# A block for the preparation of the sparse cross-attention, its first transposed context loaded one stage part earlier, and a new order at both ends of the first self-attention

## The diff under test

In the layer-3 cross-attention, five helper blocks (three transposes, the spread by heads, the head blocks, the bias row, the queries) become one block, `sparse_preparation`. In it TensorE makes the queries first, then the bias row, then four banks of head blocks, which ScalarE copies out; all eight PSUM banks are in use, so no bank is used twice. The buffer for the transposed context moves from the large block to the stage, and batch 0 of it is loaded inside `layernorm`, before the three biases. The first projection of keys then waits for no load.

In the layer-0 self-attention, the doubling of the queries (`qm2 = -2 q`) moves from VectorE to ScalarE with a semaphore of its own. At the last tiles, VectorE normalises tile 5 before it mixes tile 7, and does the tile-7 maximum and subtraction after the two small operations of the tiles 4 and 3; TensorE makes the first half of the turn of tiles 6 and 7 ahead of its waits for the sums and the additions to `x`.

```diff
--- before.py
+++ after.py
@@ -790,7 +790,65 @@
                     dve.wait_ge(x_done, NT + ONE)
 
 
-def topk_cross_attention(c, N, QT, WkT, bk):
+def sparse_preparation(c, W, WvN, WT, bias, bo, QT, N, scale):
+
+    nc = c.nc
+    BANKS = H // 4
+    with ExitStack() as st:
+        spread = c.sb(st, "spread", [128, H, D])
+        cols = c.sb(st, "bias_cols", [128, 128])
+        pt = c.ps(st, "turn", [128, 4, 128])
+        pb = c.ps(st, "bias_ps", [128, 512])
+        pq = c.ps(st, "queries", [128, B * S])
+        pn = c.ps(st, "blocks", [128, BANKS, 512])
+        turned, weights_ready, cols_made = c.sem("turned"), c.sem("weights_ready"), c.sem("cols_made")
+        spread_done, q_made, q_ready = c.sem("spread_done"), c.sem("q_made"), c.sem("q_ready")
+        bias_made, bias_ready = c.sem("bias_made"), c.sem("bias_ready")
+        block_made, block_ready = c.sem("block_made"), c.sem("block_ready")
+
+        with nc.Block() as block:
+            @block.tensor
+            def _(pe):
+                for n in range(3):
+                    last = pe.transpose(pt[:, n, :], W[:, n, :], c.ident[:])
+                last.then_inc(turned, 1)
+                pe.wait_ge(weights_ready, 1 + ONE)
+                for n in range(0, B * S, 512):
+                    last = pe.matmul(pq[:, n:n + 512], WT[:, 0, :], c.xnT[:, n:n + 512], start=True, stop=True)
+                last.then_inc(q_made, 1)
+                pe.wait_ge(cols_made, 1 + ONE)
+                pe.matmul(pb[:, 0:D], cols[:], WT[:, 2, :], start=True, stop=True).then_inc(bias_made, 1)
+                for n in range(BANKS):
+                    pe.wait_ge(spread_done, 4 * n + 4 + ONE)
+                    pe.matmul(pn[:, n, :], WvN[:], spread[:, 4 * n:4 * n + 4, :], start=True, stop=True
+                              ).then_inc(block_made, 1)
+
+            @block.vector
+            def _(dve):
+                dve.tensor_scalar(cols[:], c.ones[:], bias[:, 2:3], None, ALU.mult).then_inc(cols_made, 1)
+                dve.wait_ge(turned, 1 + ONE)
+                dve.tensor_copy(WT[:], pt[:, 0:3, :]).then_inc(weights_ready, 1)
+                dve.wait_ge(weights_ready, 1 + ONE)
+                for h in range(H):
+                    dve.tensor_scalar(spread[:, h, :], WT[:, 2, :], c.headmask[:, h:h + 1], None, ALU.mult
+                                      ).then_inc(spread_done, 1)
+                dve.wait_ge(q_made, 1 + ONE)
+                dve.tensor_scalar(QT[:], pq[:], bias[:, 0:1], scale, ALU.add, ALU.mult).then_inc(q_ready, 1)
+                dve.wait_ge(bias_made, 1 + ONE)
+                dve.tensor_tensor(c.bias_row[:], pb[:, 0:D], bo[:], ALU.add).then_inc(bias_ready, 1)
+                dve.wait_ge(q_ready, 1 + ONE)
+                dve.wait_ge(bias_ready, 1 + ONE)
+
+            @block.scalar
+            def _(act):
+                for n in range(BANKS):
+                    act.wait_ge(block_made, n + 1 + ONE)
+                    act.activation(N[:, 4 * n:4 * n + 4, :], pn[:, n, :].rearrange("p (h d) -> p h d", d=D), ACT.Copy
+                                   ).then_inc(block_ready, 1)
+                act.wait_ge(block_ready, BANKS + ONE)
+
+
+def topk_cross_attention(c, N, QT, WkT, bk, ctxT):
 
     nc = c.nc
     NC = len(KC)
@@ -804,7 +862,6 @@
     PARTS = 4
     PAIR = 2 * TB
     with ExitStack() as st:
-        ctxT = c.sb(st, "ctxT", [128, 2, K])
         ctxN = c.sb(st, "ctxN", [128, 2, NC, D + 4])
         KT = c.sb(st, "KT", [128, 2, K])
         stat = c.sb(st, "stat", [128, 2, H, S])
@@ -881,7 +938,6 @@
                     sp.dma_start(ctxN[0:K - n * 128, j, n, 0:D], c.dram["ctx_1024"][b, n * 128:K, :]
                                  ).then_inc(loaded[j], 16)
 
-                load_turned(0)
                 load(0)
                 load_turned(1)
                 for b in range(1, B):
@@ -903,7 +959,8 @@
 
                 def project(b, n):
                     o, w = KB[n]
-                    pe.wait_ge(turned_loaded[b % 2], 16 * (b // 2 + 1) + ONE)
+                    if b:
+                        pe.wait_ge(turned_loaded[b % 2], 16 * (b // 2 + b % 2) + ONE)
                     if b == 0:
                         keys = psS[:, o:o + w]
                     else:
@@ -1224,22 +1281,18 @@
         QT = c.sb(st, "QT", [128, B * S])
         WT = c.sb(st, "WT", [128, 3, D])
         bias = c.sb(st, "biases", [128, 3])
+        ctxT = c.sb(st, "ctxT", [128, 2, K])
         with ExitStack() as s2:
             W = c.sb(s2, "W", [128, 4, D])
             WvN = c.sb(s2, "WvN", [128, D])
             bo = c.sb(s2, "bo", [128, D])
-            bv_row = c.sb(s2, "bv_row", [128, 128])
             layernorm(c, [(W[:, 0, :], d["L3_xattn_Wq"]), (W[:, 1, :], d["L3_xattn_Wk"]),
                          (W[:, 2, :], d["L3_xattn_Wo"]), (WvN[:], d["L3_xattn_Wv"]),
-                         (bo[:], row_bcast(d["L3_xattn_bo"]))]
+                         (bo[:], row_bcast(d["L3_xattn_bo"])), (ctxT[:, 0, :], c.ctxT[0])]
                      + [(bias[:, n:n + 1], d[f"L3_xattn_{v}"].rearrange("(p a) -> p a", a=1))
                         for n, v in enumerate(("bq", "bk", "bv"))])
-            turn_all(c, [(WT[:, n, :], W[:, n, :]) for n in range(3)])
-            head_blocks(c, s2, WvN[:], WT[:, 2, :], N)
-
-            spread_bias(c, bias[:, 2:3], WT[:, 2, :], bo)
-            project(c, QT, WT[:, 0, :], c.xnT, bias[:, 0:1], 8.0 ** -0.5)
-        topk_cross_attention(c, N, QT, WT[:, 1, :], bias[:, 1:2])
+            sparse_preparation(c, W, WvN, WT, bias, bo, QT, N, 8.0 ** -0.5)
+        topk_cross_attention(c, N, QT, WT[:, 1, :], bias[:, 1:2], ctxT)
 
 
 def spread_bias(c, col, w, bo):
@@ -1324,6 +1377,7 @@
         q_made, k_made, v_made = c.sem("q_made"), c.sem("k_made"), c.sem("v_made")
         rows_ready, neg_ready = c.sem("rows_ready"), c.sem("neg_ready")
         q_ready, qsq_raw, q_forms = c.sem("q_ready"), c.sem("qsq_raw"), c.sem("q_forms")
+        q_doubled = c.sem("q_doubled")
         k_ready, v_ready, v_filled = c.sem("k_ready"), c.sem("v_ready"), c.sem("v_filled")
         pool_order, mask_ready, biased = c.sem("pool_order"), c.sem("mask_ready"), c.sem("x_biased")
         kb_ready, ksq_ready, dots_ready, far_ready = (c.sem(n) for n in ("kb_ready", "ksq_ready", "dots_ready", "far_ready"))
@@ -1422,11 +1476,13 @@
 
                 def far(t, part):
                     if part == 0:
-                        pe.wait_ge(q_forms, 2 * (t // 4) + 2 + ONE)
+                        pe.wait_ge(q_forms, t // 4 + 1 + ONE)
                         if t == 0:
                             pe.wait_ge(rows_ready, 1 + ONE)
                         if t >= 2:
                             pe.wait_ge(inverted, t - 1 + ONE)
+                    if part == 1:
+                        pe.wait_ge(q_doubled, t // 4 + 1 + ONE)
                     if part == 2:
                         pe.wait_ge(ksq_ready, t + 1 + ONE)
                     for b in range(2):
@@ -1475,6 +1531,8 @@
                 for i in range(NT + 4):
                     if i == 2:
                         pe.wait_ge(v_ready, 8 + ONE)
+                    if i - 2 < NT <= i:
+                        turn(i - 2, 0)
                     if i == 4:
                         pe.wait_ge(ot_ready, 1 + ONE)
                     elif i >= 5:
@@ -1484,6 +1542,8 @@
                     if 0 <= i - 4 < NT:
                         output(i - 4)
                     for part in range(3):
+                        if part == 0 and i >= NT:
+                            continue
                         if part == 0 and i + 1 < NT:
                             dots(i + 1)
                         if i + 1 < NT:
@@ -1500,6 +1560,8 @@
                     act.wait_ge(q_made, n + 1 + ONE)
                     act.activation(qT[:, cols], query_bank(n), ACT.Identity, bias=bias[:, 0:1]).then_inc(q_ready, 1)
                     act.activation(qsq[:, cols], query_bank(n), ACT.Square, bias=bias[:, 0:1]).then_inc(qsq_raw, 1)
+                    act.wait_ge(q_ready, n + 1 + ONE)
+                    act.activation(qm2[:, cols], qT[:, cols], ACT.Copy, scale=-2.0).then_inc(q_doubled, 1)
 
                 def values(p):
                     src = psM[:] if p % 2 == 0 else psT[:].rearrange("p a t -> p (a t)")
@@ -1574,8 +1636,6 @@
 
                 def query_forms(n):
                     cols = slice(n * HALF, n * HALF + HALF)
-                    dve.wait_ge(q_ready, n + 1 + ONE)
-                    dve.tensor_scalar(qm2[:, cols], qT[:, cols], -2.0, None, ALU.mult).then_inc(q_forms, 1)
                     dve.wait_ge(qsq_raw, n + 1 + ONE)
                     dve.tensor_scalar(qsq[:, cols], qsq[:, cols], EPS / 8, None, ALU.add).then_inc(q_forms, 1)
 
@@ -1592,14 +1652,16 @@
                         dve.wait_ge(neg_ready, t - 1 + ONE)
                     dve.reduce_max(mx[:, t % 2, :], P[:, t % 3], axis=X).then_inc(max_found, 1)
 
-                def mix_and_shift(t):
```

(14 more changed lines are left out.)

## What the kernel has to compute

```
xn = layernorm(x)                                  # both stages begin so
# layer 0 self-attention, 16 heads of 8, causal
q, k, v = split(xn @ w_qkv + b_qkv)
dot = q k^T (per head);  dist2 = |q|^2 + |k|^2 - 2 q k^T
p = softmax(dot^2 / (dist2 + 1e-6), causal)
x = x + (p @ v) @ w_out + b_out
# layer 3 cross-attention, 16 heads of 8, 1601 context rows, top 32
q = (xn @ Wq + bq) / sqrt(8); k = ctx @ Wk + bk; v = ctx @ Wv + bv
s = q k^T;  p = softmax of s over its 32 largest entries
x = x + (p @ v) @ Wo + bo
```

## Where the time went without the edit

| what | value |
|---|---|
| time, median of 3 runs | 4364.22 us (4359.03 to 4367.62) |
| the profiled execution | 4360.38 us, span 4358.7 us |
| busy: TensorE, VectorE, ScalarE, GpSimd | 80%, 78%, 65%, 23% of the span |
| window 2633.50 to 2657.30 (preparation) | VectorE 8.65 us busy, TensorE 11.19 us at a granted clock of 0.64 |
| window 534.00 to 559.60 (end of the self-attention) | VectorE 10.13 us busy, TensorE 13.09 us at a granted clock of 0.50 |

### Its profile

How to read it: one execution, slowest core, us unless ns; L and a number is a source line. 1 busy time by engine, 2 the same in 40 slices (tenths; PEclk the granted TensorE clock), 3 DMA queues, 4 the chain that set the end, 5 groups by cost and what they waited for, 6 DMA issues and landing times. The chain is left out here.

```text
span 4358.7 us, 70735 instructions
## 1 busy us (share of the span) xinstructions
PE 3495.7 (80%) x25855; PEld 2827.9 (65%) x25855; DVE 3400.7 (78%) x5326; ACT 2819.5 (65%) x4654; POOL 1014.7 (23%) x929
## 2 busy tenths in 40 slices
PE   6445749999999788999999885777777777777788
PEld 3334337999999566999999852555555555555576
DVE  4675877777777624877787656999999999999844
ACT  3112616666666444666666534999999999999832
POOL 0000503111210201211121011434444343443310
PEclk9555869999999889999999987999999999999998
DMA  8743011111110121111110001000000000000000
GB/s 275 107 61 106 4 41 39 39 31 39 39 31 16 24 64 36 39 31 31 39 39 24 22 7 41 16 16 16 31 16 16 16 16 31 16 16 9 1 23 19
DMA packets 186341, 161.29 MB, mean 37 GB/s; under 512 B 7996, under 2 KB 174092, under 8 KB 185996
## 3 DMA queue, kind: packets, MB, share of 16 engines
q1 hardware_dynamic: 182604, 142.83, 12.4%
q10 hardware_dynamic: 3392, 13.93, 0.9%
HBM read 127.36 MB, written 20.20 MB: 34 GB/s over the span
## 5 line engine op out<-in xcount | busy, mean ns | idle before, releaser
L559 PEld LDWEIGHTS psU<-ctxN,ST 128*128 128x128 f32 x6656 | 853.7, 191 | 98.5 <-issue 39.8
L559 PE MATMUL psU<-ctxN,ST 128*128 128x129 f32 x6656 | 868.1, 275 | 20.8 <-issue 20.8
L1169 DVE MAX8 top<-pairs 128x8 f32<-128x801 f32 (+1 forms) x512 | 709.2, 1406 | 8.9
L1134 POOL TENSOR_TENSOR P<-P,EX 128x1601 f32<-128x1601 f32 x128 | 459.6, 3591 | 711.2 <-ACT P L1049 711.2
L645 ACT ACTIVATE ST<-ST 128x512 f32<-128x512 f32 (+1 forms) x832 | 513.1, 625 | 167.2 <-DVE ST L747 163.2
L944 PE MATMUL psU<-ctxN,PT 128*128 128x129 f32 (+1 forms) x3328 | 439.7, 285 | 173.8 <-ACT PT L1057 173.8
L747 DVE TENSOR_TENSOR ST<-ST,psB 128x512 f32<-128x512 f32 (+1 forms) x832 | 556.3, 677 | 3.2 <-PE psB L578 3.2
L733 DVE TENSOR_TENSOR psA<-psA,ST 128x512 f32<-128x512 f32 x640 | 446.6, 698 | 137.2 <-ACT ST L637 69.4
L944 PEld LDWEIGHTS psU<-ctxN,PT 128*128 128x128 f32 (+1 forms) x3328 | 404.2, 197 | 196.8 <-ACT PT L1057 196.6
L1174 DVE MATCH_REPLACE8 pairs<-top,pairs 128x801 f32<-128x801 f32 (+1 forms) x384 | 482.2, 1256 | 0.0
L547 PE MATMUL psS<-statL,ctxH 128*128 128x512 f32 x832 | 393.6, 473 | 5.6 <-ACT ST L637 2.7
(11 more groups left out here) (505 smaller groups left out, 6194.6 us busy)
## 6 DMA issues: line engine op xcount, KB each, us to landing
ctxN<-in_ctx SPq DMA_DIRECT2D x48, 768.0 KB
ahead_ctxT<-ctxT_scratch SPq DMA_DIRECT2D x32, 800.5 KB, 4.3
ctxT_scratch<-trn ACTq DMA_DIRECT2D x16, 800.5 KB
ctxT<-ctxT_scratch SPq DMA_DIRECT2D x16, 800.5 KB, 6.1
nat<-in_ctx SPq DMA_DIRECT2D x16, 768.0 KB
dist_scratch<-dd SPq DMA_DIRECT2D x8, 800.5 KB
skewed<-in_ctx SPq DMA_DIRECT2D x8, 768.0 KB
ctx_late<-in_ctx SPq DMA_DIRECT2D x8, 768.0 KB
```

Source lines behind the costliest of these rows:

```text
L559: last = pe.matmul(psU[:, q, 0:D + 1], ST[0:n, i % SLOTS, q * 128:q * 128 + 128], ctxN[0:n, j, k, 0:D + 1], start=(k == 0 and q % 2 == 0), ...
L1134: pool.tensor_tensor(P[:, j, :], P[:, j, :], EX[:, j, :], ALU.mult).then_inc(p_ready, 1)
L1169: dve.max(top[:, j, 8 * n:8 * n + 8], pairs[:, j, 0:width]).then_inc(listed, 1)
```

## On the chip

The edit hardly moved the run time (-0.43%).

The changed kernel took 4347.16 us (median of five runs, 4345.91 to 4350.22) against 4364.9 us for the kernel before (median of five, 4359.03 to 4368.87): ratio 0.9957, 95% interval 0.9944 to 0.9970. The prediction was 4346 us. Measured once more on one chip together with the experiments, it took 4347.97 us against 4361.56 us: ratio 0.9971, interval 0.9960 to 0.9981. The gain is thus some 14 to 18 us.

A forecast was written before the change was run, and what follows sets the result against it. No single engine bounds the changed places, which are chains of engines waiting for one another. Savings of 11.5 us (sparse cross-attention), 5.5 and 0.5 us (self-attention) make 17.5 us, giving 4346 us, range 4339 to 4356 us.

The forecast's parts named there:

- The block: Sparse cross-attention preparation: five serial blocks of 19.7 us become about 10 us, saving 9 to 10 us, or 6 at low clock.
- The four banks of head blocks: Inside the joined preparation block: 3.4 us if the clock has risen by then, 6.8 us if it stays low.
- The early load: Large block's first projection: 4.4 us of waiting for the transposed context go; 2 us charged for the load in the normalisation.
- the charge on the normalisation: Cross-attention normalisation: the 800 KB load must land before its block ends, with the biases queued behind; 2 us charged.
- The sum for the sparse cross-attention: Sparse cross-attention stage, joined preparation and early load together, less the normalisation's charge: 11.5 us saved.
- shift as a whole: The 128 steps after the sparse cross-attention's preparation, some 1,500 us long, were to move as a whole.
- The danger that the forecast named: The 128 steps take 0.15 us more each as loads or buffers fall otherwise: 19 us cost, about 4366 us.
- The self-attention: Self-attention: reordered end brings the last products about 5.5 us earlier; doubling off VectorE at the start saves 0.5 us.

## Looking back

### Why the prediction was right

**The main cause.** The kernel became faster, 4364.9 to 4347.16 us (ratio 0.9957, interval 0.9944 to 0.9970), chiefly because five helper blocks in series in the preparation of the sparse cross-attention became one. From the first weight transpose to the GpSimd block the trace shows 20.20 us before and 9.78 us after, and with the block alone in the old kernel it showed 9.82 us. With the products inside that block in their old order it took 12.90 us: about 7 us come from joining the blocks (with one copy for the three transposes, a PSUM bank for each product and ScalarE for the copies) and 1.7 to 3.1 us, by the place of the clock, from giving TensorE the queries while VectorE spreads the weights. The second cause is the end of the self-attention, where the new order of VectorE and TensorE turned 31.54 us into 26.20 us, and with that end alone in the old kernel 26.19 us. That the two medians lie 17.7 us apart, as forecast (17.5), is in part luck: the spans of the two profiles differ by 13.4 us, and the pair measured again by 13.6 us. The mechanism is right by its stretches: 17.0 us went where the forecast had 17.5.

**The block, forecast at 9 to 10 us.** The block was to save 9 to 10 us; it saved a little more, 10.42 us. The four banks of head blocks were put at 3.4 us if the clock had risen by then, and the block's saving at 6 us if it had not. They took 3.60 us in the profile. TensorE had been at work since 2631.12 us but for 0.65 us, and from 2636.00 us its granted clock was 1.00, after 0.52 in the 4.9 us before. The Trainium skill, "TensorE: Matmul & The Clock Gate", section "What's actually happening", says that a gate sets the clock by how busy the engine has been recently. By that, keeping TensorE busy with the queries is what made the head blocks cheap, and the traces agree: made first in the block they took 6.35 us, and behind the queries 3.60 us. But the moment of the rise isn't fixed by the code. In the kernel without the early load and in the one whose load only its user waits for, it came later in the same block: the head blocks took 4.57 and 4.67 us and the block 11.14 and 11.25 us. The full 10.42 us thus needed some luck.

**The early load, forecast at 4.4 us saved and 2 us paid.** Loading the first transposed context in the normalisation was to end a wait of 4.4 us in the large block, and that wait did go: the first projection of keys starts with its block. The normalisation grew by 2.97 us, not 2, since its end waits for the biases behind the 800 KB load (a wait of 4.7 us for the last bias, 2.0 before), and the first projection then ran longer at the low clock (+0.82 us). The term that was mis-sized is thus the charge on the normalisation. The load's own worth is about 1 us: the kernel without it took 4348.97 us, with it 4347.97 us. Both lie within the spread of the runs. Alone in the old kernel it took 0.5 us off the way to the first scores, yet that kernel was 5.0 us slower (4366.12 us against 4361.11 us); its profile is 9.5 us longer than that of the kernel before, with 2.8 us more behind the first scores and 7.4 us more in stages that nothing changed. When only the first projection waits for it, the normalisation takes 6.33 us again, and the kernel took 4341.86 us, 6.1 us less than the whole change; its profile shows 3.0 us of such a gain behind the first scores, at the clock's place.

**The sum for the sparse cross-attention, forecast at 11.5 us.** Up to the first scores it was 11.24 us, and two misses cancelled in it: the early load cost 3.8 us and not 2, while the block, for which 11.5 us leaves 9.1, gave 10.42 us. That the 128 steps behind them "shift as a whole" was the weak step: in the profile they and the rest gave 3.54 us back. The second scores took 5.78 us at 1.2 GHz where they had taken 2.98 us at 2.4 GHz, and the stage behind the first scores was 3.2 us longer. Two kernels with the same old code in this stage, one with the end of the self-attention changed and one with both its ends, show 2.98 us with 1480.5 us and 5.78 us with 1483.4 us, so this goes with the place of the clock's low stretch. The danger that the forecast named, each of the 128 steps 0.15 us slower because loads or buffers fall otherwise, did not come: with the block and the load moved and only its user waiting for it, this part took 1480.5 us, as in the kernel before (1480.6 us).

**The self-attention, forecast at 5.5 us at the end and 0.5 us at the start.** Right: 5.34 and 0.42 us. VectorE's small inverse had stood behind the mixing of the last tile; ahead of it, TensorE gets the sums of tile 5 earlier, with the same 15.94 us of VectorE work in the stretch. TensorE's own early turns of the tiles 6 and 7 have a share in this that no run separates: 3.5 us are won when the products of tile 6 begin, and the last 1.8 us at tile 7, whose turn no longer stands behind the additions to `x`. The middle of the stage gained another 2.11 us in the profile, which was not forecast and is not the change: it took 44.5 us with the old self-attention (only the block changed) and 46.7 us with the new one when the whole change ran again.

**What stays open.** Timed alone, the block gave 4.3 us, the self-attention 4.0 us and the load minus 5.0 us, 3.3 us together, where the whole gives 13.6 to 17.7 us. In the stretches that the change touches the profiles agree far better: 10.2, 6.4 and 0.6 us alone, 17.2 us together, against 17.0 and 17.1 us for the whole. The runs of one kernel spread over 4 to 20 us. In the profiles, the clock's place moved a span by up to 5 us, and the stages that no kernel changed differed by up to 9.5 us (2723.8 to 2733.3 us); what moves the latter no run shows. Each kernel has one profile, or two for the whole change, so how its median divides is not shown either. The size of each part is best read from its stretch of the trace.

### What to carry to other kernels

Short preparations that each run as a block of their own spend a good part of their time at the seams: 20.2 us shrank to 12.9 us by joining, with the same products in the same order. When a change is worth less than the spread of the times, cut each profile into stretches that the change touches and stretches that it does not, and compare the first. Inside a joined block, give TensorE first what waits for no other engine. A load that is moved into an earlier block should be waited for by its user, not by the end of that block: here that wait was 3 us of 4.4 us gained. In the last iterations of a pipeline, put the small operations that release other engines ahead of the big ones.

### What the runs showed of the hardware

At the start of the self-attention VectorE and GpSimd work side by side. In the kernel before, and then after:

```profile
460.16 2.75 DVE L1578 TENSOR_SCALAR qm<-qT 128x512 f32<-128x512 f32 x1 [1.68 <-ACT qT L1501]
460.62 2.02 POOL L1377 MEMSET V<- 128x2304 f32 x1
```

```profile
461.05 0.63 ACT L1564 ACTIVATE qm<-qT 128x512 f32<-128x512 f32 x1
461.07 2.02 POOL L1431 MEMSET V<- 128x2304 f32 x1
461.19 2.18 DVE L1640 TENSOR_SCALAR qsq<-qsq 128x512 f32<-128x512 f32 x1 [2.25 <-ACT qsq L1562]
```

The doubling of 128x512 queries took 2.75 us on VectorE in the kernel before, while GpSimd worked on its multiplication and its memset, and 1.10 us the second time. The small addition behind it took 0.63 and 1.26 us there; in the kernel after it took 2.18 us, when it began just behind the GpSimd memset, and 0.41 us the second time. The lengths follow GpSimd: the five longer ones (2.75, 0.63, 1.10, 1.26 and 2.18 us) all ended 0.28 or 0.29 us after the end of a GpSimd instruction. On ScalarE the doubling took 0.63 us beside the same memset. The delay moved from one VectorE instruction to the next, and the addition ended 15.53 us after the normalisation began in place of 16.10 us, which is why moving the doubling brought only 0.4 us. The Trainium skill, "SBUF — State Buffer", section "SBUF: two separate sides", says that a VectorE instruction in a two-port mode and a GpSimd instruction share a port pair that the first to start holds for its whole instruction, while ScalarE waits for nobody; the trace agrees, with 2.18 us on VectorE, ending 0.28 us after the memset, and 0.63 us on ScalarE.

Stages of unchanged code differed with the place of TensorE's low stretches: by 2.1 us in the self-attention's middle (46.74 or 44.63 us, at a granted clock of 0.82 or 0.92) and by 3 us in the sparse cross-attention (1483.4 or 1480.5 us, with the second scores at 5.78 or 2.98 us).
